# First stage of a fused attention and feed-forward kernel: half of the tiles turned by TensorE, all normed by VectorE, statistics two tiles ahead

**Trace summary.** The page is one execution under the profiler, slowest core; times in us unless marked ns, Lnnn a source line. Parts: engine busy times, 40 slices in busy tenths (PEclk is TensorE's granted clock), DMA queues, the critical chain, the costliest instruction groups (busy, mean ns, idle before and its releaser), DMA issues.

```text
span 617.7 us, 9777 instructions; the slowest of 8 cores (611.2 to 617.7 us)
## 1 busy us (share of the span) xinstructions
PE 464.9 (75%) x3776; PEld 237.7 (38%) x3776; DVE 304.0 (49%) x575; ACT 326.4 (53%) x341; POOL 24.5 (4%) x58
## 2 busy tenths in 40 slices
PE   0000726447799999999999999876999999999974
PEld 0000202112255555555555555533444444444431
DVE  2622173534454444444444544175567676686542
ACT  0513082933489999999999999701102112121022
POOL 8000000000700000000000000000000000000000
PEclk9999958585799999999999999997999999999988
DMA  7999899613599999000000000563052243113211
GB/s 201 248 199 231 207 222 267 103 34 68 79 155 176 175 173 177 12 10 11 10 11 10 11 10 10 154 206 68 0 171 100 72 146 94 35 68 80 58 68 68
DMA packets 73246, 64.80 MB, mean 105 GB/s; under 512 B 63152, under 2 KB 65200, under 8 KB 69232
## 3 DMA queue, kind: packets, MB, share of 16 engines
q1 hardware_dynamic: 63968, 48.25, 30.9%
q0 software_dynamic: 9232, 15.93, 17.3%
HBM read 57.03 MB, written 8.39 MB: 106 GB/s over the span
## 4 chain that ended last, share of the span: by engine, by line
ACT 40%; PE 38%; DVE 6%; SPq 6%; DMA 4%; issue 4%; DVEq 0%; ACTq 0%
ACT eS L729 36%; PE psF L598 18%; PE psW L575 8%; SPq L307 5%; PE psA L425 3%; DMA slab<-lnb 3%; PE psB L425 2%; DMA xtmp<-x_full 2%; DVE st L807 2%; PE psX L453 1%; ACT lnb L670 1%; PE psF L611 1%; PE psF L608 1%; PE psS L514 1%; PE psW L589 1%
## 5 line engine op out<-in xcount | busy, mean ns | idle before, releaser
L729 ACT ACTIVATE eS<-psS 128x1536 bf16<-128x1536 f32 x171 | 230.6, 1517 | 10.7 <-PE psS L514 10.7
L514 PE MATMUL psS<-QX,cT 128*128 128x512 bf16 x512 | 142.5, 388 | 15.0 <-ACT eS L729 14.5
L598 PE MATMUL psF<-Wt,lnT 128*128 128x512 bf16 x512 | 118.0, 386 | 3.8 <-DVE xr L1010 3.8
L537 PEld LDWEIGHTS psO<-V,eS 128*128 128x128 bf16 x2048 | 89.1, 98 | 45.6 <-issue 1.6
L537 PE MATMUL psO<-V,eS 128*128 128x65 bf16 x2048 | 96.6, 194 | 0.8 <-ACT eS L729 0.8
L598 PEld LDWEIGHTS psF<-Wt,lnT 128*128 128x128 bf16 x512 | 50.4, 99 | 65.2 <-issue 8.2
L425 PE MATMUL psA<-slab,wqkva_b 128*128 128x512 bf16 x64 | 21.8, 515 | 65.0 <-DMA slab<-lnb 64.8
L514 PEld LDWEIGHTS psS<-QX,cT 128*128 128x128 bf16 x512 | 37.9, 98 | 55.6 <-ACT eS L729 28.9
L575 PE MATMUL psW<-wo_b,woL 128*128 128x512 bf16 x224 | 49.5, 379 | 4.0 <-ACT a_sb L759 3.8
L807 DVE BATCH_NORM_STATS2 st<-xtmp 128x6 f32<-128x512 f32 x64 | 39.5, 679 | 17.4 <-DMA xtmp<-x_full 16.9
L876 DVE CAST QX<-psO 64x512 bf16<-64x512 f32 x30 | 20.5, 683 | 55.6 <-PE psO L497 55.6
(11 more groups left out here) (107 smaller groups left out, 375.5 us busy)
## 6 DMA issues: line engine op xcount, KB each, us to landing
xtmp<-x_full SPq DMA_DIRECT2D x16, 1024.0 KB, 7.6
Wt<-wt POOLq DMA_DIRECT2D x16, 512.0 KB, 53.7
xr<-x_full SPq DMA_DIRECT2D x8, 1024.0 KB, 6.5
out<-xr SPq DMA_DIRECT2D x7, 1024.0 KB, 3.9
wo_b<-wo POOLq DMA_DIRECT2D x1, 4096.0 KB, 32.1
wqkva_b<-wqkva POOLq DMA_DIRECT2D x1, 1024.0 KB, 34.6
out<-xr SPq DMA_DIRECT2D x4, 256.0 KB, 2.5
agw_b<-agw POOLq DMA_DIRECT2D x1, 544.0 KB, 77.3
```

Source lines behind the costliest of these rows:

```text
L514: mm = te.matmul(psS[e % NS][:, j * 512:(j + 1) * 512], cT[:, kt * 128:(kt + 1) * 128], QX[i % 3][:, :], start=True, stop=True)
L537: mm = te.matmul(psO[i % 2][:, t * 65:(t + 1) * 65], eS[e % NE][:, j * 512 + t * 128:j * 512 + (t + 1) * 128], Vsb[kt][:, h * 65:(h + 1) * ...
L598: te.matmul(psF[:, c * 512:(c + 1) * 512], lnT2[q % 2][:, t * 128:(t + 1) * 128], Wt_sb[t][:, c * 512:(c + 1) * 512], start=(t == 0), stop ...
L729: ac.activation(eS[e % NE][:, 0:n], psS[e % NS][:, 0:n], AF.Exp, scale=SCALE).then_inc(a_exp, 1)._wait_ge(t_S, e + 1)
```

**Old kernel.**

| | before |
|---|---|
| time, median of 3 | 621.09 us |
| the profiled execution's own time | 619.2 us |
| its span on the slowest core (core 7) | 617.7 us |
| spans of the 8 cores | 611.2 to 617.7 us |
| granted TensorE clock, mean of each core | 0.934 to 0.937 |
| TensorE busy | 464.9 us (75%) |
| ScalarE busy | 326.4 us (53%) |
| VectorE busy | 304.0 us (49%) |
| DMA | 64.80 MB, mean 105 GB/s |

**Task.**

```python
h = _layernorm(x)
q = rms_norm(h @ wq_a, q_a_norm_w) @ wq_b
ckv = h @ wkv_a
compressed_kv, k_pe = ckv[..., :64], ckv[..., 64:]
kv = rms_norm(compressed_kv, kv_a_norm_w) @ wkv_b
q_pe = apply_rope(q_pe, cos, sin)
k_pe = apply_rope(k_pe, cos, sin)
attn = softmax(query_states @ key_states.T * SOFTMAX_SCALE)
out = (attn @ value_states) @ wo
x = x + _layernorm(out)
x = x + _layernorm(ffn(_layernorm(x)))
```

**Modification.** Tiles 0 to 7 are turned by TensorE with matmuls against the identity into `psP`, and ScalarE copies them from there into the slab; tiles 8 to 15 still go through the transposing DMA. VectorE norms all tiles (one subtract-and-multiply), ScalarE keeps the reciprocal deviations. Statistics run two tiles ahead of the norm, with four buffers for them and four for `lnb`. The next load stands ahead of the transpose in SyncE's program; the three small loads of that queue stand behind the first six tiles, and GpSimd's weight loads wait for the statistics of tiles 0, 2 and 4 and have layouts made contiguous on the host (`agw` too). The projection is split in two halves, with a tile's turning between them; rms statistics, rotary keys, latents and values move to other tiles of the next group, and the first two heads' queries move from behind the loop into it.

```diff
 GR = 4
 NXT = 6
+NST = 4
+NLN = 4
+NPE = 8
...
-        st6 = [one.take(f"st6{i}", [128, 24], F32) for i in range(2)]
-        mv = [one.take(f"mv{i}", [128, 2], F32) for i in range(2)]
-        rstd = [one.take(f"rstd{i}", [128, 1], F32) for i in range(2)]
-        nbias = [one.take(f"nbias{i}", [128, 1], F32) for i in range(2)]
+        st6 = [one.take(f"st6{i}", [128, 24], F32) for i in range(NST)]
+        mv = [one.take(f"mv{i}", [128, 2], F32) for i in range(NST)]
+        rstd = [one.take(f"rstd{i}", [128, 1], F32) for i in range(NST)]
         xtmp = [one.take(f"xtmp{i}", [128, D], F32) for i in range(NXT)]
-        lnb = [one.take(f"lnb{i}", [128, D]) for i in range(3)]
+        lnb = [one.take(f"lnb{i}", [128, D]) for i in range(NLN)]
...
                 load(rt)
+            for dst, src in ((qnw_b, qnw_d), (kvnw_b, kvnw_d), (gateb_b, gateb_d)):
+                sp.dma_start(out=dst[:, :], in_=src[:, :]).then_inc(d_small, 16)
             for rt in range(RT_F):
                 sp.wait_ge(x_ln, rt + 1)
-                if rt >= 2 * GR:
-                    sp.wait_ge(t_PB, rt // GR - 1)
-                sp.dma_start_transpose(
-                    out=slab[rt // GR % 2][:, :].rearrange("p (t r) -> p t r", r=512)[
-                        :, :, rt % GR * 128:(rt % GR + 1) * 128],
-                    in_=lnb[rt % 3][:, :]).then_inc(d_T[rt % 3], 16)
                 if rt + NXT < RT_F:
                     load(rt + NXT)
+                if rt >= NPE:
+                    if rt >= 2 * GR:
+                        sp.wait_ge(t_PB, rt // GR - 1)
+                    sp.dma_start_transpose(
+                        out=slab[rt // GR % 2][:, :].rearrange("p (t r) -> p t r", r=512)[
+                            :, :, rt % GR * 128:(rt % GR + 1) * 128],
+                        in_=lnb[rt % NLN][:, :]).then_inc(d_T[rt % NLN], 16)
...
-            pl.dma_start(out=wqkva_b[:, :].rearrange("p (t c) -> p t c", c=256),
-                         in_=wqkva_d.rearrange("(t p) c -> p t c", p=128)).then_inc(d_wqkva, 16)
             pl.memset(eps_b[:, :], EPS_LN).then_inc(p_eps, 1)
             pl.memset(eps_r[:, :], EPS_RMS).then_inc(p_eps, 1)
-            pl.dma_start(out=cosk_b[:, :], in_=cosk_d[:, :]).then_inc(d_rope, 16)
-            pl.dma_start(out=sink_b[:, :], in_=sink_d[:, :]).then_inc(d_rope, 16)
-            pl.dma_start(out=wkvbv_b[:, :], in_=wkvbv_d[:, :]).then_inc(d_wkvbv, 16)
-            pl.dma_start(out=wqbaug_b[0:64, 0:NH * 192].rearrange("p (h c) -> p h c", c=192)[:, :, 64:192],
-                         in_=wqbaug_d.rearrange("p (h c) -> p h c", c=128)).then_inc(d_wq, 16)
-            pl.dma_start(out=wqnt_b[:, :], in_=wqnt_d[:, :]).then_inc(d_wqk, 16)
-            pl.dma_start(out=wknt_b[:, :], in_=wknt_d[:, :]).then_inc(d_wqk, 16)
...
+            pl.wait_ge(v_stat, 1)
+            pl.dma_start(out=wqkva_b[:, :], in_=wqkva_d[:, :]).then_inc(d_wqkva, 16)
+            pl.wait_ge(v_stat, 3)
+            pl.dma_start(out=cosk_b[:, :], in_=cosk_d[:, :]).then_inc(d_rope, 16)
+            pl.dma_start(out=sink_b[:, :], in_=sink_d[:, :]).then_inc(d_rope, 16)
+            pl.dma_start(out=wkvbv_b[:, :], in_=wkvbv_d[:, :]).then_inc(d_wkvbv, 16)
+            pl.wait_ge(v_stat, 5)
+            pl.dma_start(out=wqbaug_b[0:64, 0:NH * 192], in_=wqbaug_d[:, :]).then_inc(d_wq, 16)
+            pl.dma_start(out=wqnt_b[:, :], in_=wqnt_d[:, :]).then_inc(d_wqk, 16)
+            pl.dma_start(out=wknt_b[:, :], in_=wknt_d[:, :]).then_inc(d_wqk, 16)
...
+            def transposes(rt):
+                te.wait_ge(x_ln, rt + 1)
+                for half in range(2):
+                    if rt >= 1:
+                        te.wait_ge(a_slab, 2 * rt - 1 + half)
+                    for t in range(8):
+                        tt = half * 8 + t
+                        mm = te.matmul(psP[half][:, t * 128:(t + 1) * 128],
+                                       lnb[rt % NLN][:, tt * 128:(tt + 1) * 128], ident_b[:, :],
+                                       start=True, stop=True)
+                    mm.then_inc(t_T, 1)
...
+            def project_a(g):
                 if g == 0:
                     te.wait_ge(d_wqkva, 16)
                 for rt in range(GR * g, GR * (g + 1)):
-                    te.wait_ge(d_T[rt % 3], 16 * (rt // 3 + 1))
+                    if rt >= NPE:
+                        te.wait_ge(d_T[rt % NLN], 16 * ((rt - NPE) // NLN + 1))
+                if GR * g < NPE:
+                    te.wait_ge(a_slab, 2 * min(GR * (g + 1), NPE))
...
+                for t in range(RT_F):
...
+                mm.then_inc(t_PA, 1)
+            def project_b(g):
+                for t in range(RT_F):
...
+                mm.then_inc(t_PB, 1)
...
+                g = rt // GR - 1
+                if g >= 1 and rt % GR == 0:
+                    values(GR * g - 2)
+                    values(GR * g - 1)
+                if g >= 0 and rt % GR == 0:
+                    project_a(g)
+                if rt < NPE:
+                    transposes(rt)
+                if g >= 0 and rt % GR == 0:
+                    project_b(g)
+                if g >= 0 and rt % GR == 1:
+                    squares(g)
+                if g >= 0 and rt % GR == 3:
+                    values(GR * g)
+                    values(GR * g + 1)
+                if rt == NPE + 1:
+                    te.wait_ge(a_slab, 2 * NPE)
+                    merge_qk()
+                if rt == NPE + 2:
+                    te.wait_ge(v_wq, 1)
+                    te.wait_ge(v_wqk, 1)
+                    te.wait_ge(p_one, 3)
+                    te.wait_ge(v_ct, 1)
+                    first_query(0, psP[1])
+                    first_query(1, psP[0])
             values(RT_F - GR - 2)
+            project_a(RT_F // GR - 1)
+            project_b(RT_F // GR - 1)
...
-            def norm(rt):
-                i2 = rt % 2
-                ac.wait_ge(v_nb, rt + 1)
-                if rt >= 3:
-                    ac.wait_ge(d_T[rt % 3], 16 * (rt // 3))
-                ac.activation(lnb[rt % 3][:, :], xtmp[rt % NXT][:, :], AF.Identity,
-                              bias=nbias[i2][:, 0:1], scale=rstd[i2][:, 0:1]).then_inc(x_ln, 1)
+            def slab_out(rt):
+                for half in range(2):
+                    ac.wait_ge(t_T, 2 * rt + half + 1)
+                    if rt >= 2 * GR and half == 0:
+                        ac.wait_ge(t_PB, rt // GR - 1)
+                    ac.activation(
+                        slab[rt // GR % 2][:, :].rearrange("p (t r) -> p t r", r=512)[
+                            :, half * 8:(half + 1) * 8, rt % GR * 128:(rt % GR + 1) * 128],
+                        psP[half][:, :].rearrange("p (t r) -> p t r", r=128),
+                        AF.Identity).then_inc(a_slab, 1)
...
-                    values_out(rt // GR * GR - GR + 1)
+                g = rt // GR - 1
+                if rt + 2 < RT_F:
+                    inv_std(rt + 2)
+                if g >= 1 and rt % GR == 0:
+                    values_out(GR * g - 2)
+                    values_out(GR * g - 1)
+                if rt < NPE:
+                    slab_out(rt)
+                if g >= 0 and rt % GR == 0:
+                    square(g)
+                if g >= 0 and rt % GR == 1:
+                    inv_rms(g)
+                if g >= 0 and rt % GR == 3:
+                    values_out(GR * g)
+                    values_out(GR * g + 1)
...
-                i2 = rt % 2
+            def norm(rt):
                 ve.wait_ge(a_rstd, rt + 1)
+                if rt - NLN >= NPE:
+                    ve.wait_ge(d_T[rt % NLN], 16 * ((rt - NPE) // NLN))
+                elif rt >= NLN:
+                    ve.wait_ge(t_T, 2 * (rt - NLN + 1))
+                ve.tensor_scalar(lnb[rt % NLN][:, :], xtmp[rt % NXT][:, :], mv[i2][:, 0:1],
+                                 rstd[i2][:, 0:1], ALU.subtract, op1=ALU.mult).then_inc(x_ln, 1)
...
                 ve.wait_ge(t_PB, g + 1)
                 if g >= 1:
                     ve.wait_ge(v_kp, g)
+                if g >= 2:
+                    ve.wait_ge(v_qx, g - 1)
...
+            ln_stats(0)
+            ln_stats(1)
+            for rt in range(RT_F):
+                g = rt // GR - 1
+                if rt + 2 < RT_F:
+                    ln_stats(rt + 2)
+                norm(rt)
+                if g >= 0 and rt % GR == 1:
+                    rope_keys(g)
+                if g >= 0 and rt % GR == 2:
+                    latents(g)
+                if rt == NPE - 1:
+                    ve.wait_ge(d_wq, 16)
+                    ve.wait_ge(d_small, 48)
+                    ve.tensor_scalar(wq3[:, :, 64:192], wq3[:, :, 64:192], qnw_b[:, 0:1], None,
+                                     ALU.mult).then_inc(v_wq, 1)
+                if rt == NPE + 1:
+                    ve.wait_ge(t_wqk, 1)
+                    ve.wait_ge(v_wq, 1)
```

(100 more changed lines are left out.)

**Predicted.** The first stage was taken as bound by serial transposing DMAs: start near 57 us, 49 for eight, 4 of waits, slab full near 110, plus 8.4: about 119 against 158.5, saving 39 of 621, so 582 us, range 570 to 597.

**Outcome.** Faster: a run takes 3.3% less time than it did.

The changed kernel takes 599.34 us (median) against 619.67 us for the kernel before, measured again beside it: a ratio of 0.967, interval 0.964 to 0.971. That is about 20 us, half of the 39 that were forecast, and the time lies above the stated range. Both medians are of all runs of a series, and each series holds one disturbed run, which the ratio leaves out, as does the median of the experiment with all tiles on the DMA further down.

A forecast was written before the change was run, and what follows sets the result against it.

The forecast's parts named there:

- the serial queue of transposing DMAs: Old first stage: the transposes on SyncE's queue were the bound, the first two 11.53 and 13.80 us, loads waiting behind.
- this queue sets the pace from tile 8 on: New first stage: eight transposing DMAs, alone in order on SyncE's queue, cost 44 to 54 us, taken as 49.
- VectorE's waits for the projections of groups 1 and 2: First stage, VectorE: these waits now block its norms and may add 4 us.
- The price of about 5.5 us for a transpose: SyncE's queue: the old kernel's last six transposes took 32.94 us, 5.5 us each, with few loads beside them.
- Start of the first transposing DMA: First stage: tile 8 is normed behind tile 10's statistics; tile 10 arrives near 51 us, the DMA starts near 57.
- From there to the last landing: First stage, eight transposes: 49 us plus 4 us of VectorE's waits, so the last slab is full near 110 us.
- Last projection: End of the first stage: adds 8.4 us, its start's distance from the first exponential in the kernel before.
- Everything behind the first exponential: After the first stage: left as it was, so time saved earlier comes off the total almost one to one.
- VectorE's norm: First stage, per tile: about 1.35 us, the same form as the second stage's, beside 2.47 us of statistics.
- The rival that was named: Eight transposes at 12 us each beside loads: end at 153 us, kernel about 624 us; no separate chance given.
- the later loads set the pace: First stage: the prediction had loads as the pace only at first, tiles 4.1 us apart with weights beside them.

**Why the prediction was right in direction and wrong in size.**

**Main cause of the gain: the first slab is full earlier, because TensorE turns its tiles.** Before, the first two transposing DMAs, beside the loads, held SyncE's queue for 11.5 and 13.8 us, and the first projection started at 64.0 us. With TensorE turning a tile in 1.87 us and ScalarE copying it out in 1.94 us it starts at 44.5 us. That is 19.5 of the 19.8 us by which the first exponential moved. With all tiles put back on the DMA, and everything else of the change kept, the first projection started at 75.8 us and the kernel took 631.5 us against 599.3 with the change and 618.1 before: the turning alone carries the gain, and the rest of the change without it is slower than the kernel before.

**Main cause of the shortfall: VectorE, which runs its program in order, waits for projections ahead of norms that could run.** The prediction said that the old stage is bound by the serial queue of transposing DMAs, that in the new one this queue sets the pace from tile 8 on, 49 us for eight, and that VectorE's waits for the projections of groups 1 and 2 "may add 4 us". This is the step that failed, in its price and in its wait.

The price of about 5.5 us for a transpose was read from a merged row of the kernel before, six transposes in 32.94 us, which runs from the first start to the last end. Taken one by one, these six held the queue for 1.75 to 2.15 us, and 20.7 of the 32.94 us the queue waited for ScalarE's norm (durations in ns, min/median/max; the waits of SyncE's queue from 110.2 to 143.2 us):

```profile
L307 SPq DMA_TRANSPOSE slab<-lnb x6: 1752/1944/2149, 110.3 to 141.0; - x6
```

```profile
SPq L303 <- ACT lnb L670: 20.7, 5, 11.9
```

So the queue was the bound of the old stage up to its first projection only, and after the change it was not the pace at all: with the ten later loads of x left out, each of the eight transposes held it for at most 2.3 us, they were still spread over 54 us, and the kernel took 598.1 us.

The waits on VectorE were 8.6 and 6.4 us for groups 1 and 2, 15.0 where 4 were forecast, and 4.6 us for group 0, which the forecast left out: 19.6 in sum. They closed a loop: the projection releases the rotary step, behind which stand VectorE's statistics and norms of the next tiles, and on these hang the turning and the slab, and over ScalarE also the values' matmuls that stand ahead of the next projection in TensorE's program. The slab is not always the last to come: the second one was full at 69.6 us, and its projection started at 74.5, behind those matmuls; the last projection did wait for its slab. The change did not make this loop; the rotary step stood ahead of the next tiles' statistics before, too. One turn of it took 30.0, 31.4 and 22.9 us after the change, against 29.1, 27.7 and 29.3 before, 84.2 us in sum against 86.1, and 30.1, 31.9 and 22.7 with all tiles on the DMA, so the later groups won next to nothing from fewer transposes. With the steps of VectorE that wait for a projection moved behind the group's last norm, and no other engine's program touched, the turns took 24.0, 24.6 and 17.8 us, and the kernel 580.5 us, 18.8 us less than with the change as it is, where 17.3 were missing to the forecast of 582.

The Trainium skill says on the page "PSUM — Partial Sum Buffer", section "Engine vs sequencer instructions", that the queues of ScalarE and VectorE are strict FIFO. The trace agrees: VectorE sat idle for 8.63 us with the rotary step at its head, while the next norm's input, statistics and reciprocal deviation were there.

**The other terms of the sum.** The forecast put the first exponential at 118.4 us (57 + 49 + 4 + 8.4), it came at 138.7, 20.3 late:

- Start of the first transposing DMA: 57 forecast, 71.6 measured, 14.5 late, the largest error of the sum. With VectorE's waits gone it still started at 67.8, so only 3.7 us of this is waiting. The rest is loads and work that was left out, not taken apart further: the first eight tiles' statistics started 5.5 us apart ((45.48 - 6.82) / 7), not 4.1, and the rotary keys, latents and weights of group 0 stand on VectorE ahead of tile 8's norm.
- From there to the last landing: 53 forecast (49 and 4 for the waits), 56.4 measured (71.55 to 127.96). The sum is nearly right by luck: transposes at far less than 5.5 us each, and far more waiting than 4 us. In the reordered kernel the same stretch took 39 us, from 67.8 to 106.8 us at the latest (last start 101.8, landing at most 5.0 us), and in 8.6 of them the queue still waited for norms.
- Last projection: 8.4 forecast, 10.1 measured from its start to the first exponential. It started on a TensorE that had been idle for 3.9 us, and the clock granted over it was 0.73, a mix of the two levels 1.2 and 2.4 GHz; before, with the first queries right ahead of it, it was 0.90.

**What held.** Everything behind the first exponential stayed as it was (459.2 and 458.9 us), VectorE's norm took 1.34 us, and the queue was the bound of the old stage up to its first projection. The rival that was named, transposes of 12 us each, did not come: the longest of the eight held the queue 6.7 us. With all tiles on the DMA, though, two of 20 us did. The forecast of 582 us is met by the reordered kernel (580.5 us), but by errors that cancel: a start 11 us late, a stretch of transposes 14 us shorter than the 53 forecast, and 4 us in which the last projection stood behind the values' matmuls.

That the later loads set the pace fell: with the ten of them left out, the kernel took 598.1 us. The first ones do pace the start: up to 31.1 us the chain of waits lies on them.

**What to carry to other kernels.**

When work moves onto an engine that also holds steps waiting for another engine, don't price the move by its busy time: VectorE was busy 14 of every 20 us here and still set the pace, because one wait at the head of its queue stopped norms that were ready. Look for the loop (who releases the step, and what stands behind it), compare the time of one turn before and after, and put the steps that wait behind the work that can run, if nothing needs them soon. A stage gains at its start and in its turns separately; here the change bought the first, 19.5 us, and the order of one engine's program the second, 18 us.

A merged row is no price. Six transposes in 32.94 us look like 5.5 us each and were 2 us each, with the queue waiting in between. Before a row that runs from a first start to a last end is divided by its count, look at the single durations, and at what the engine waited for.

**What the runs showed of the hardware that was not expected.**

- One and the same transposing DMA, 128 rows of 2048 bf16, held SyncE's queue for 1.7 to 2.0 us and landed in 4.3 us when the loads were over; it held the queue for 6.7 and 6.1 us right behind the last loads, 11.5 and 13.8 us beside the first loads, and 20.0 and 20.9 us with all tiles on the DMA and the loads issued ahead, where the slowest took 38.3 us to land. For the loads from the seventh on it is shown that they are the reason: with them left out, all eight transposes held the queue for 1.8 to 2.3 us and landed in 4.3 to 4.5 us. How they slow it is not shown.
- The Trainium skill, page "Advanced Engine Details and Errata", section "X-Bar Transpose (TRN2)", has transposing DMAs as fast as regular ones, at 350 to 400 GB/s. Here 0.52 MB in 4.27 us are 123 GB/s for a single one with no load beside it, and 38.3 us are 14 GB/s; a regular DMA of twice the size, the store of an output tile, landed in 4.0 us (median). For single transposes of this size the measurement decides.
